# Earlier transfers, spread PSUM banks, an unsplit last expert visit, and four identity products in a block of attention and routed experts

### Which function is being tuned?

```python
mod = (silu(c) @ wmod).reshape(2, 6, 1, 128)
sa, ca, ga, sb, cb, gb = (mod[:, i] for i in range(6))   # ga, gb kept at least 0.25 from 0
h = layernorm(x) * (1 + ca) + sa
q, k, v = split(h @ w_in + b_in)                         # 16 heads of 8
attn = softmax(q @ k.T / sqrt(8)) @ v
x = x + ga * (attn @ w_out + b_out)
h = layernorm(x) * (1 + cb) + sb
probs = softmax(h @ gate_w.T + gate_b)
cw = top-2 entries of probs, the others 0
for e in range(8):
    y = relu(h @ w1[e] + b1[e]); y = relu(y @ w2[e] + b2[e])
    out = out + cw[..., e:e + 1] * (y @ w3[e] + b3[e])
x = x + gb * out
```

### What does the change do?

Five edits. GpSimd issues its six transfers of the first pair of heads ahead of `mean_rstd` and of the memset of VS, and the six later ones behind `mean_rstd`; `keep_busy` in the lead does 16 products where it did 12. V's products of group 2 go to bank 5 in place of the bank shared by all four groups, so that groups 1 and 3 wait for the copies of groups 0 and 1; two small results (B12 and the value bias) move bank for this. The last visit (15) multiplies its last layer in float32 and isn't split: `SPLIT` is now a range, 8 to 14. TensorE's wait for the last rows of the attention's output (`o_rdy`) moves from ahead of `gate_transposes(0)` to ahead of the `spread_sums` that needs them. And in the attention's tail an identity product (`keep_busy(1, 3)`: 128 x 128, float32, to bank 3) stands behind each of the four pairs of gate products.

```diff
@@ -143,7 +143,8 @@
         GATES = (2, 6)
         MAXT = ps[0:2 * PARTS * CH, AV, QW:QW + P // 2].bitcast(bf16)
         B3_SUM = ps[0:4 * NX, ST0, 0:O]
-        B12 = ps[:, ST0, O:O + 2 * NX]
+        B12 = ps[:, AV, W - 2 * NX:W]
+        V_BANKS = (GATE, GATE, ST0 + 1, GATE)
 
 
         x_in = [sem(f"x_in{g}") for g in range(G)]
@@ -197,7 +198,7 @@
         VISITS = B * NX
         BEHIND = 2
         ASIDE = 2
-        SPLIT = 8
+        SPLIT = range(NX, VISITS - 1)
 
         def visit(v):
 
@@ -306,6 +307,9 @@
             first_block(eng, a, 0, 1, 2, 3, first_in, first_in)
             first_block(eng, a, 0, 0, 3, 0, first_in, None)
             first_block(eng, a, 0, 2, 1, 5, None, first_in)
+
+        def first_others(eng, a):
+
             first_block(eng, a, 1, 0, 3, 0, None, first_keys)
             first_block(eng, a, 1, 1, 2, 3, None, first_keys)
             first_block(eng, a, 1, 2, 1, 5, None, first_keys)
@@ -374,6 +378,7 @@
                 raw_weights(v)
 
             first_pair(sp, 0)
+            first_others(sp, 0)
             stack_pair(1)
             stack_pair(2)
             for v in range(2):
@@ -444,11 +449,12 @@
 
             for g in range(G):
                 rstd_of(g, 0)
+            first_pair(pool, 1)
             link(nc.gpsimd.tensor_scalar(mean_rstd[:, :], mv[:, GB * GT:, 0], -1.0, None, ALU.mult))
             pool.wait_ge(ln_rstd, G)
             nc.gpsimd.tensor_tensor(mean_rstd[:, :], mean_rstd[:, :], rstd[:, GB * GT:], ALU.mult).then_inc(shift_rdy, 1)
+            first_others(pool, 1)
             nc.gpsimd.memset(VS[:, :, :, D:D + 1], 1.0).then_inc(stacks_set, 1)
-            first_pair(pool, 1)
 
             def split_max(u):
                 s = u % 4
@@ -668,7 +674,7 @@
                 b, k0 = g // GB, (g % GB) * GT
                 for t in range(GT):
                     ins = nc.scalar.copy(VS[:, b * H:(b + 1) * H, k0 + t, 0:D],
-                                         ps[:, GATE, t * P:(t + 1) * P].rearrange("p (h d) -> p h d", h=H))
+                                         ps[:, V_BANKS[g], t * P:(t + 1) * P].rearrange("p (h d) -> p h d", h=H))
                 ins.then_inc(v_rdy, 1)
 
             QK = ((q_mm, q_parts, q_hi), (k_mm, k_parts, k_hi))
@@ -806,7 +812,7 @@
             def upper_half(v, j):
 
                 act.wait_ge(h2_scaled, 2 * v + j + 1)
-                if 2 * (v - SPLIT) + j >= 4:
+                if 2 * (v - SPLIT.start) + j >= 4:
                     act.wait_ge(h3_mm, 2 * (v - 2) + j + 1)
                 nc.scalar.copy(h2_hi(v, j), h2(v, j)).then_inc(h2_upper, 1)
 
@@ -824,7 +830,7 @@
 
                 if s < ASIDE:
                     hidden2(s, j)
-                if s >= SPLIT:
+                if s in SPLIT:
                     upper_half(s, j)
 
             gate_columns(0)
@@ -977,7 +983,7 @@
 
             def lower_half(v, j):
 
-                dve.wait_ge(h2_upper, 2 * (v - SPLIT) + j + 1)
+                dve.wait_ge(h2_upper, 2 * (v - SPLIT.start) + j + 1)
                 nc.vector.tensor_tensor(h2_lo(v, j), h2(v, j), h2_hi(v, j).bitcast(f32),
                                         ALU.subtract).then_inc(h2_lower[j], 1)
 
@@ -1007,7 +1013,7 @@
                     max_join(i // KT)
                 if i == 14:
                     dve.wait_ge(bvo_mm, 1)
-                    nc.vector.tensor_tensor(bout_bc[:, :], ps[:, ST0 + 1, 0:P], bout_bc[:, :], ALU.add).then_inc(bvo_rdy, 1)
+                    nc.vector.tensor_tensor(bout_bc[:, :], ps[:, ST0, 0:P], bout_bc[:, :], ALU.add).then_inc(bvo_rdy, 1)
 
             for g in EARLY:
                 reciprocals(g)
@@ -1095,7 +1101,7 @@
                 if s + 1 < VISITS:
                     split_h1(s + 1, 0)
                 weighs(s, 0, True)
-                if s > SPLIT:
+                if s - 1 in SPLIT:
                     lower_half(s - 1, 1)
                 if s == 0:
                     reciprocals(GB + 1)
@@ -1106,7 +1112,7 @@
                     residual(GB + 1)
                 if s == 6:
                     route_second(1)
-                if s >= SPLIT and s < VISITS:
+                if s in SPLIT:
                     lower_half(s, 0)
                 if s == 5:
                     route_logits(1)
@@ -1171,9 +1177,11 @@
                 g, t = tile // GT, tile % GT
                 if t == 0:
                     pe.wait_ge(hT_rdy, max(g, GB) + 1)
-                if t == 0 and g >= 1:
-                    pe.wait_ge(v_rdy, g)
-                ins = mm(ps[:, GATE, t * P:(t + 1) * P], hT[:, tile * P:(tile + 1) * P], w_in_sb[:, 2 * E:3 * E],
+                if t == 0 and g == 2:
+                    pe.wait_ge(k_hi, G)
+                if t == 0 and g in (1, 3):
+                    pe.wait_ge(v_rdy, (g + 1) // 2)
+                ins = mm(ps[:, V_BANKS[g], t * P:(t + 1) * P], hT[:, tile * P:(tile + 1) * P], w_in_sb[:, 2 * E:3 * E],
                          start=True, stop=True)
                 if t == GT - 1:
                     ins.then_inc(v_mm, 1)
@@ -1187,9 +1195,9 @@
 
             def value_bias():
 
-                pe.wait_ge(k_hi, G)
+                pe.wait_ge(q_hi, G)
                 pe.wait_ge(late_in, 16 * 4)
-                mm(ps[:, ST0 + 1, 0:P], bqk[:, 2:3].to_broadcast([P, P]), w_out_sb[:, :],
+                mm(ps[:, ST0, 0:P], bqk[:, 2:3].to_broadcast([P, P]), w_out_sb[:, :],
                    start=True, stop=True).then_inc(bvo_mm, 1)
 
             pe.wait_ge(consts, 1)
@@ -1200,7 +1208,7 @@
                 project_qk(g, 0, 1)
             modulation(range(2, 6), 1)
             gate_rows()
-            keep_busy(12)
+            keep_busy(16)
 
             def row_scores(i, first):
 
@@ -1260,6 +1268,7 @@
                 if first == 0:
                     pe.wait_ge(w3_in, 16)
                     pe.wait_ge(b2_rdy, 1)
+                    pe.wait_ge(bvo_rdy, 1)
                 for e in range(first, first + NX // 2):
                     ins = mm(B3_SUM, b2_diag[:, e, :, :].rearrange("p k n -> p (k n)"), w3_sb[:, e, :],
                              start=(e == 0), stop=(e == NX - 1))
@@ -1289,7 +1298,7 @@
                 if i == 13:
                     value_bias()
                 if i == 12:
-                    pe.wait_ge(q_hi, G)
+                    pe.wait_ge(rows_rdy, 1)
                     pe.wait_ge(b12_in, 32)
                     tr(B12, b12_rows[:, :], ident[0:2 * NX, 0:2 * NX]).then_inc(b12_mm, 1)
                 if i in (16, 17):
@@ -1357,12 +1366,12 @@
                     pe.wait_ge(b3_rdy, 1)
                     pe.wait_ge(cw_split, b + 1)
                     mm(ps[:, 4 + g, :], b3_stack[:, :], cw_parts[:, j, :], start=True, stop=False)
-                if v < SPLIT:
+                if v not in SPLIT:
                     pe.wait_ge(h2_scaled, 2 * v + j + 1)
                     ins = mm(ps[:, 4 + g, :], w3_sb[:, e, :], h2(v, j), start=False, stop=(e == NX - 1))
                 else:
                     pe.wait_ge(w3_rdy, 2 if e >= NX // 2 else 1)
-                    pe.wait_ge(h2_lower[j], v - SPLIT + 1)
+                    pe.wait_ge(h2_lower[j], v - SPLIT.start + 1)
                     for n, (wp, part) in enumerate(((0, h2_hi), (1, h2_hi), (0, h2_lo))):
                         ins = mm(ps[:, 4 + g, :], w3_parts[:, e, wp, :], part(v, j), start=False,
                                  stop=(e == NX - 1 and n == 2))
@@ -1413,6 +1422,7 @@
                     xn_transposes(0, G, 0, (0, 1))
                 if j == TAIL + 3:
                     gate(0, (0, 1))
+                    keep_busy(1, 3)
                 if j == TAIL + 4:
                     first_layer(0, 0)
                 attends(j, 2)
@@ -1444,13 +1456,13 @@
                     xn_transposes(1, G, 1, (2, 3))
                 if j == TAIL + 3:
                     gate(1, (2, 3))
+                    keep_busy(1, 3)
                 if AHEAD + 3 * j + 2 < STEPS:
                     row_scores(AHEAD + 3 * j + 2, 0)
                 attends(j, 6)
 
             pe.wait_ge(probs_rdy, 2 * STEPS)
             spread_sums(GB)
-            pe.wait_ge(o_rdy, ROUNDS)
             gate_transposes(0)
             for s in range(VISITS + BEHIND):
                 for j in range(2):
@@ -1463,6 +1475,7 @@
                     if (s, j) == (0, 0):
                         project_out(GB)
                     if (s, j) == (1, 0):
+                        pe.wait_ge(o_rdy, ROUNDS)
                         spread_sums(GB + 1)
                     if (s, j) == (2, 0):
                         project_out(GB + 1)
```

### Where does the old version spend its time?

The page is one execution under the profiler, slowest core; times in us unless marked ns, Lnnn a source line. Parts: engine busy times, 40 slices in busy tenths (PEclk is TensorE's granted clock), DMA queues, the critical chain, the costliest instruction groups (busy, mean ns, idle before and its releaser), DMA issues.

```text
span 450.1 us, 10018 instructions
## 1 busy us (share of the span) xinstructions
PE 427.3 (95%) x3703; PEld 178.1 (40%) x3703; DVE 398.1 (88%) x528; ACT 357.8 (79%) x559; POOL 150.3 (33%) x319
## 2 busy tenths in 40 slices
PE   8899999999999999999999999999999999989995
PEld 7545322222222222222222222222244476756773
DVE  4788899999999999999999999999976578696795
ACT  1664788989989999899898998989977687456873
POOL 5843687222343211312112112112125185921000
PEclk9968999999999999999999999999999899999999
DMA  7133002112031121312213022130000044405422
GB/s 204 31 47 57 4 9 36 22 26 34 14 37 21 28 33 25 42 30 30 28 23 49 14 32 29 22 38 8 5 6 6 3 128 146 144 3 186 142 71 70
DMA packets 20746, 21.21 MB, mean 47 GB/s; under 512 B 6268, under 2 KB 15562, under 8 KB 20698
## 3 DMA queue, kind: packets, MB, share of 16 engines
q1 hardware_dynamic: 17610, 19.43, 21.1%
q0 software_dynamic: 2528, 0.43, 0.7%
q10 hardware_dynamic: 560, 0.72, 0.5%
HBM read 11.77 MB, written 1.11 MB: 29 GB/s over the span
## 4 chain that ended last, share of the span: by engine, by line
DVE 54%; PE 33%; POOL 6%; ACT 3%; issue 3%; DMA 1%; ACTq 0%; DVEq 0%; POOLq 0%
DVE tile_max L897 48%; PE ps L1251 6%; PE ps L1336 4%; PE ps L1348 4%; PE ps L1237 3%; PE ps L1219 3%; PE ps L1362 3%; PE ps L1176 2%; PE ps L1367 1%; ACT probs L754 1%; PE ps L1167 1%; POOL xg L547 1%; DVE neg_max L904 1%; DMA x_sb<-in_L_attn_qkv_dram 1%; PE ps L1315 1%
## 5 line engine op out<-in xcount | busy, mean ns | idle before, releaser
L897 DVE TENSOR_REDUCE tile_max<-ps 128x2 f32<-128x1024 f32 x256 | 296.4, 1217 | 11.4 <-PE ps L1219 11.3
L754 ACT ACTIVATE probs<-ps 128x1024 f32<-128x1024 f32 x341 | 265.1, 808 | 35.6 <-PE ps L1237 31.5
L1251 PE MATMUL ps<-probs,VS 128*9 128x256 f32 x2048 | 143.5, 383 | 0.0
L1237 PE MATMUL ps<-QS,KS 51*128 51x512 bf16 x512 | 135.6, 382 | 2.2 <-ACT probs L754 0.9
L1219 PE MATMUL ps<-KS,QS 48*128 48x512 bf16 x512 | 119.4, 389 | 8.8 <-DVE tile_max L897 3.2
L1251 PEld LDWEIGHTS ps<-probs,VS 128*9 128x9 f32 x2048 | 39.4, 89 | 78.1 <-issue 50.7
L471 POOL DMA_DIRECT2D QS<-max_rows x64 | 35.7, 560 | 84.1 <-ACT max_rows L726 84.1
L1237 PEld LDWEIGHTS ps<-QS,KS 51*128 51x128 bf16 x512 | 33.9, 93 | 67.0 <-issue 34.2
L1219 PEld LDWEIGHTS ps<-KS,QS 48*128 48x128 bf16 x512 | 25.5, 93 | 75.3 <-DVE tile_max L897 45.5
L461 POOL TENSOR_TENSOR max_parts<-neg_max,zeros 128x8 bf16<-128x8 f32 x32 | 6.3, 197 | 121.8 <-DVE neg_max L904 118.3
L959 DVE TENSOR_TENSOR h_parts<-h1T,h_parts 128x512 fp32r<-128x512 f32 x32 | 25.3, 794 | 8.0 <-ACT h_parts L767 7.9
(11 more groups left out here) (175 smaller groups left out, 396.2 us busy)
## 6 DMA issues: line engine op xcount, KB each, us to landing
q_parts<-cw_rows_dram SPq DMA_DIRECT2D x16, 512.0 KB, 3.8
attnT<-o_sb SPq DMA_DIRECT2D x126, 8.0 KB
KS<-k_parts SPq DMA_DIRECT2D x30, 48.0 KB
QS<-q_parts SPq DMA_DIRECT2D x30, 48.0 KB
x_sb<-in_L_attn_qkv_dram SPq DMA_DIRECT2D x4, 256.0 KB, 5.2
QS<-max_rows POOLq DMA_DIRECT2D x64, 3.0 KB, 2.0
w<-in_L_ffn_w_dram SPq DMA_DIRECT2D x16, 64.0 KB, 1.9
sums<-o_sb SPq DMA_DIRECT2D x63, 2.0 KB
```

The lines of the kernel that those rows point to most:

```text
L754: nc.scalar.activation(probs[:, first % NH:first % NH + wide, :], ps[:, bank:bank + wide, :], ACT.Exp, scale=SCALE).then_inc(probs_rdy, wide)
L897: nc.vector.tensor_reduce(tile_max[:, (i // KT) % 4, i % KT, :], ps[:, bank:bank + 2, :], AX.X, ALU.max).then_inc(tile_done, 1)
L1237: mm(ps[:, ST0 + h % 3, :], KS[r:r + ROWS, slot, kt * P:(kt + 1) * P], QS[r:r + ROWS, slot, half * HALF:(half + 1) * HALF], start=True, st ...
L1251: ins = mm(ps[c * 32:c * 32 + D + 1, AV, 0:QW], VS[:, 2 * n + a, kt, 0:D + 1], probs[:, (2 * i + a) % NH, q * QW:(q + 1) * QW], start=(kt ...
```

### How fast was the old version?

| what | value |
|---|---|
| time, median of 3 runs (lowest, highest) | 450.93 us (448.6, 453.55) |
| the profiled execution: its time, its span | 451.85 us, 450.1 us |
| mean granted TensorE clock | 0.985 |
| busy: PE, DVE, ACT, POOL | 427.3, 398.1, 357.8, 150.3 us |
| L897, tiles' maxima on DVE: busy, mean, idle before | 296.4 us, 1217 ns, 11.4 us (11.3 behind L1219) |
| L1219, row scores on PE: busy, idle before | 119.4 us, 8.8 us (3.2 behind L897) |
| L897 in the chain that ended last | 48% of the span |
| chain from 36.65 us: ACT copy of V, then issue, then V's next products | 0.78 us, 0.14 us |
| chain from 39.25 us: the same | 0.78 us, 0.14 us |

### Did it help?

Faster: a run takes 0.6% less time than it did.

The changed kernel takes 445.51 us (median of 22 runs, 444.9 to 451.25); the kernel before, in 22 runs beside them, takes 450.37 us (446.02 to 453.67). The ratio of their times is 0.994, with a 95% interval of 0.9915 to 0.9966. This ratio leaves out runs more than 1.5% above the fastest of their kernel, which are four slow runs of the kernel before and none of the changed one. The medians of all runs are 4.86 us (1.1%) apart, their means 3.6 us (450.15 and 446.50). The profiled executions are 6.9 us apart, with spans of 450.1 and 443.2 us.

The account below looks back on a forecast made before the run. Attention was taken as bound by VectorE's maxima, what follows the last tile by TensorE. 1.3 + 3 + 0.7 + 0.8 + 1.4 = 7.2 us gave 443.7 us, taken as 444.3 us for gaps that only move; range 440.8 to 448.0 us.

Parts of the forecast that it names:

- first tile earlier: Lead: GpSimd's six issues start at about 15.0 instead of 16.41 us, so the first tile comes 1.3 us earlier.
- attention's tail, to the last exponent's end: Attention's tail: four identity products cost 0.95 us together; the low clock costs some 1.7 us; holding it gains 0.7 us.
- moved wait, to the gate transposes: Attention's tail: moving the wait gives back about 0.8 of 0.87 us.
- last visit, to the end: Last visit: cast and subtraction leave the chain, float32 product 0.86 against 0.93 us; with VectorE's order, 1.4 us gained.
- I count 3 us of VectorE's gaps: Early steps: VectorE idles 5.1 us between 20 and 50 us beside 1.8 before its first tile; 3 us counted as gained.
- The longer keep_busy and the spare bank remove most of both: Early steps: they remove most of TensorE's idling and lower clock in part of 20:30 and 40:50 us.
- behind its own idling: Early steps: TensorE's lower clock follows its idling, 2.17 us before the scores and twice 0.9 us for V's copy.

### Why was the prediction partly wrong?

The forecast was 444.3 us, with 440.8 to 448.0 as the range; the median is 445.51 us, inside it. But it was a forecast of a kernel 1.5% faster than 450.93 us, and what was measured is 0.6% by the ratio of the times (0.994) and 1.1% by the medians. The direction was right, the size was not.

**The main cause of the measured gain is the granted clock; the work is worth 1.3 to 2.0 us.** With 16 identity products in the lead instead of 12, the runs stay at the 2.4 GHz level throughout far more often. Of the changed kernel's runs, 16 of 22 had a mean clock of 0.998 or more; of the kernel before, 21 of 69. That one number, put alone into the kernel before, brought its median to 447.30 us where 450.14 us was measured beside it (means 448.14 and 449.47), and put back alone in the changed kernel it brought 445.51 to 448.18 us (means 446.50 and 448.63). At the full clock the medians of the two kernels are 446.67 and 445.37 us, 1.3 us apart; the two traces of the table below are 2.0 us apart, of which 0.3 us is an input that landed earlier. All runs of the changed kernel from 444.9 to 446.78 us had 0.998 or more, and all from 448.02 us up had 0.992 or less.

What each step was said to bring, what it brought at the full clock (the kernel before with only the 16 products, against the changed one), and what the two first profiled executions showed, in us:

| step | forecast | at full clock | first two traces |
|---|---|---|---|
| first tile earlier (0.30 of it by the input) | -1.3 | 22.04 to 20.67: -1.37 | -1.15 |
| first tile to last tile's end | -3 | 306.31 to 305.32: -0.99 | -4.49 |
| attention's tail, to the last exponent's end | -0.7 | 25.36 to 26.56: +1.20 | -0.34 |
| moved wait, to the gate transposes | -0.8 | 2.63 to 2.41: -0.22 | -0.23 |
| visits, to the last visit's first weighing | 0 | 78.87 to 78.96: +0.09 | +0.06 |
| last visit, to the end | -1.4 | 10.04 to 9.30: -0.74 | -0.74 |
| sum | -7.2 | -2.0 | -6.9 |

**The step that failed: "I count 3 us of VectorE's gaps", and with it the tail's 0.7 us.** The prediction took three low stretches of the clock from a single trace and counted their removal as part of the change, in full. But the low stretches come and go between runs of the same program: the kernel before took 446.02 to 453.67 us, and 21 of its 69 runs with a listed clock had none worth a note. What the waits themselves were worth between the first tile and the last is 1.0 us: 306.31 to 305.32 us in the table, and 306.3 us again with V's products put back in one bank. That the two first traces gave a sum of 6.9 us, close to the 7.2 forecast, is luck: one is an execution of the kernel before with three low stretches (451.85 us), the other the second shortest of the changed kernel's 22 runs (444.96 us).

**"The longer keep_busy and the spare bank remove most of both": half right.** This was said of two low stretches, at 20 to 30 and 40 to 50 us. The products hold the clock. The bank has no part in it that these runs show: with V's four groups in one bank again, 9 of 12 runs stayed at the full clock and only the waits came back, 0.9 us in the median at that clock (446.28 against 445.37 us; 0.64 and 0.47 us of them in the trace). Nor does the earlier start of GpSimd's transfers hold it: with 12 products, 2 of 12 runs were at the full clock with the early start and 2 of 12 without it. What the start brings is the first tile: with 12 products in both, it comes at 20.39 us in place of 21.47, close to the 1.3 us forecast. With 16 products it comes at 20.67, since the products now run up to the scores.

**The low clock "behind its own idling" was the wrong sign to read.** The prediction put the two early low stretches down to TensorE's waits ahead of them. TensorE idled 1.45 us ahead of the first scores in the kernel before with 16 products, where the clock held in 9 of 12 runs, and 0.25 us with the early transfers and 12 products, where it fell in 10 of 12. Both idle times are from executions that held the clock; where the low stretches of the second kernel lie, no trace shows. The third low stretch of the kernel before, in the attention's tail of its first trace, came with no wait of that kind: TensorE was busy for 9.67 of the 10 us ahead of it,

```profile
340.00:350.00 10.00, 9.67 (x92) 4.24 (x91) 5.49 (x19) 7.60 (x10) 6.48 (x7) 1.00 0.02 5
```

and the granted clock was 0.83 in the next 10 us. By the Trainium skill (page "TensorE: Matmul & The Clock Gate", Part 1) activity is what releases the throttle, and the same kernel can come out differently from run to run, depending on the phase in which it starts. The traces agree that it differs from run to run: two executions of the kernel before had a granted clock of 0.66 and 0.58 in 20 to 30 us, 1.00 and 0.73 in 30 to 40 us. On the phase no trace bears.

**The identity products in the tail were mis-sized, and the sign of their sum was wrong.** The prediction had them cost 0.95 us and hold a clock whose loss costs 1.7, a gain of 0.7. They were priced at 0.24 us each, from the 12 of the lead, where 24 records overlap in 2.84 us. In the chain that ended last they stand with 0.32 us each, four times:

```profile
342.50 0.32 PE ps L1142 x2
...
343.69 0.32 PE ps L1142 x2
...
344.36 0.32 PE ps L1142 x2
...
346.10 0.32 PE ps L1142 x2
```

That makes 1.28 us, and the tail grew by 1.20 us. A low stretch there costs 1.57 us up to the last exponent's end (26.93 us in the trace without the products, 25.36 at the full clock in the kernel before with 16 products in the lead). So up to that point the products win 0.37 us against a low stretch. Behind it the 0.37 us is lost again: from the last tile's end to the last visit's first weighing it took 107.93 us with the products, 107.91 us without them and with the low stretch, and 106.86 us in the kernel before with 16 products in the lead, which has neither. Without them the median was 445.35 us, the same, the mean was 1.0 us lower, and five of eleven runs took 444.07 to 444.4 us, under the changed kernel's best. So the products cost about 1.1 us where the clock would have held, and these runs show no gain from them where it would have fallen.

**The moved wait gave 0.22 us, not 0.8.** The 0.87 us of waiting for the copy to o_sb was read from an execution with the low clock in the tail, where it was the only wait ahead of the gate transposes. At the full clock it isn't. TensorE has `spread_sums` in front of them, which waits for VectorE's reciprocals and ends just as the transposes begin; the kernel before with 16 products waits 0.68 us there too, and the copy to o_sb then holds TensorE for about 0.2 us only. In the changed kernel:

```profile
353.90 1.13 PE L1316 MATMUL ps<-rsum,head_cols 64*128 64x128 f32 x8 [0.67 <-DVE rsum L996]
354.96 1.05 PE L1385 MATMUL ps<-ident,cw 128*32 128x128 f32 x8
```

VectorE's reciprocals stand behind its gate chain, which ends late against the exponents at the full clock. In the trace with a low stretch in the tail and no identity products they come in time, and from the last exponent's end to the gate transposes it takes 1.69 us, against 2.63 us in the first trace of the kernel before, which has a low stretch there too: in such an execution the moved wait gives 0.94 us, about what was forecast.

**The last visit gave 0.74 us, not 1.4.** The cast and the subtraction left the chain. But the price of the float32 product was counted for one token group (0.86 us against 0.93 us for the three), and there are two. Before, the three products of the first group ran while VectorE was still at the second; now the float32 products of both stand one behind the other, 1.88 us, behind the last split visit. This term was read from traces only; no run undid it alone. Every one of the eight traces supports its size: from the last visit's first weighing to the end it is 9.29 or 9.30 us in the five kernels with the edit, 10.03 to 10.05 us in the three without.

### What carries over to other kernels?

Where a trace shows stretches at the lower clock, take the clock and the time of many runs before pricing an edit: sort the runs by the clock, compare kernels at the same one, and count separately how often each has it. Look at the means as well: where the times fall into separate levels, a median can jump from one to the next (2.8 us here, with means 1.3 us apart). An identity product costs little where TensorE would wait anyway, but it is not free once it reaches the next work: with four more in the lead of the changed kernel the scores start 0.27 us later (20.23 against 19.96 us), although the input landed 0.29 us sooner. One in a stretch where TensorE is busy is paid in every run. And read a wait from an execution at the clock that the changed kernel will have: when it is taken away, look for the next one that ends nearly as late before counting its full length.

### What had not been expected of the hardware

The number of products, not the idle time just ahead of the scores, went with the clock: with 16 in the lead 34 of 46 runs of three kernels were at 0.998 or more (16 of 22, 9 of 12, 9 of 12), with 12 only 25 of 93 (21 of 69 of the kernel before, and 2 of 12 of each of two others). What in TensorE's activity decides it was not tried further. One size of loss comes back: runs at 0.992 lie mostly 2.5 to 3.2 us above the full clock of their kernel (448.2 against 445.0 us with 12 products, 449.77 against 447.24 us before).
